# One-hots of the routing stage as whole-tile broadcast compares in half width, with the key projections and the shared expert moved around them

## The diff under test

The eight pairs of one-hot instructions of a tile become three: a compare of 8 x 64 elements, a compare of 8 x 128 elements (each of two tensors in f16, one of them repeated along the last axis), and a scaling of the first by the token number. `low` and `high` are f16 in place of f32. The spread's result lies in the bank `lg` in place of `up`. PE turns all of the context first, then computes latent keys, shared expert block 0 and rotated keys ahead of the positions, and shared expert blocks 1 to 3 and the down part behind them, between the first spreads. ACT and POOL follow this order. A hunk with two more semaphores and one that splits a method of the keys into two are left out here.

```diff
@@ -868,7 +868,8 @@
         idx = sb("idx", [P, NT, K0], U32)
         at = sb("at", [P, NT * K0], U32)
         low_u, high_u = sb("low_u", [P, NT * K0], U32), sb("high_u", [P, NT * K0], U32)
-        low, high = sb("low", [P, NT * K0]), sb("high", [P, NT * K0])
+        low, high = sb("low", [P, NT, K0], F16), sb("high", [P, NT, K0], F16)
+        onee = [sb(f"onee{i}", [P, K0, E0], F16) for i in range(2)]
         onec = [sb(f"onec{i}", [P, K0, CAP], F16) for i in range(NH)]
         ev = [sb(f"ev{i}", [P, K0, E0], F16) for i in range(NH)]
@@ -999,7 +1000,7 @@
             def spread(t):
                 pe.wait_ge(hot_done, t + 1)
                 for k in range(K0):
-                    mm = pe.matmul(up[:, 0, 0:E0], onec[t % NH][:, k, :], ev[t % NH][:, k, :],
+                    mm = pe.matmul(lg[:, 0, :], onec[t % NH][:, k, :], ev[t % NH][:, k, :],
                                    start=(t == 0 and k == 0), stop=(t == NT - 1 and k == K0 - 1),
                                    skip_group_check=True)
                 mm.then_inc(spread_done, 1)
@@ -1011,31 +1012,36 @@
                 if f:
                     logits_of(f - 1)
             logits_of(FILLS - 1).then_inc(logits_done, 1)
-            for b in range(4):
-                shared_up(b)
-                fill(True, AHEAD_CTX + b)
-            for f in range(AHEAD_CTX + 4, FILLS):
+            for f in range(AHEAD_CTX, FILLS):
                 fill(True, f)
             pe.wait_ge(turned_out, 2 * FILLS)
+            for q in range(4):
+                keys.latent_keys(pe, q)
+            shared_up(0)
+            for q in range(4):
+                keys.rotated_keys(pe, q)
             positions()
+            shared_up(1)
+            shared_up(2)
+            spread(0)
+            shared_up(3)
             pe.wait_ge(shd_done, 1)
+            pe.wait_ge(keys.raw_out, 8)
             for p in range(NT // 2):
+                if p % 2 == 0:
+                    spread(1 + p // 2)
                 shared_down(p)
-            for t in range(4):
-                keys.latent_keys(pe, t)
+            pe.wait_ge(sh_out, NT // 2)
+            for t in range(5, 7):
                 spread(t)
-            pe.wait_ge(sh_out, NT // 2)
-            for t in range(4, 8):
-                keys.rotated_keys(pe, t - 4)
+                keys.key_products(pe, t - 5)
+            for t in range(7, 9):
                 spread(t)
-            for t in range(8, 10):
-                keys.key_products(pe, t - 8)
+                keys.query_products(pe, t - 7)
+            for t in range(9, 13):
                 spread(t)
-            for t in range(10, 12):
-                keys.query_products(pe, t - 10)
-                spread(t)
-            for t in range(12, 16):
-                keys.output_products(pe, t - 12)
+                keys.output_products(pe, t - 9)
+            for t in range(13, 16):
                 spread(t)
 
         @block.scalar
@@ -1056,15 +1062,22 @@
             act.wait_ge(logits_done, 1)
             act.activation(score[:], lg[:], ACT.Sigmoid).then_inc(score_done, 1)
             act.activation(tg_f[:], gate_f[:], ACT.Tanh).then_inc(tanh_done, 1)
-            for b in range(4):
+            def shared_inner(b):
                 act.wait_ge(up_done, b + 1)
                 if b >= 2:
                     act.wait_ge(h_done, b - 1)
                 act.activation(gate_h[b % 2][:], up[0:I0, 0, :], ACT.Silu).then_inc(silu_done, 1)
                 act.copy(up_h[b % 2][:], up[0:I0, 1, :]).then_inc(silu_done, 1)
-                turned_fill(True, AHEAD_CTX + b)
-            for f in range(AHEAD_CTX + 4, FILLS):
+
+            for f in range(AHEAD_CTX, FILLS):
                 turned_fill(True, f)
+            for q in range(4):
+                keys.copy_latent(act, q)
+            shared_inner(0)
+            for q in range(4):
+                keys.copy_rotated(act, q)
+            for b in range(1, 4):
+                shared_inner(b)
             for p in range(NT // 2):
                 act.wait_ge(down_done, p + 1)
                 if p >= NS:
@@ -1079,21 +1092,24 @@
             pool.tensor_scalar(minus[:], ident[:], -float(CAP), None, ALU.mult).then_inc(tables_done, 1)
             pool.wait_ge(tanh_done, 1)
             pool.tensor_scalar(shd_g[:], shd[:], tg_f[0:I0, 0:1], None, ALU.mult).then_inc(shd_done, 1)
-            for b in range(4):
+            def shared_inner(b):
                 pool.wait_ge(silu_done, 2 * b + 2)
                 pool.tensor_tensor(hT[:, b * 512:(b + 1) * 512], gate_h[b % 2][:], up_h[b % 2][:], ALU.mult
                                    ).then_inc(h_done, 1)
+
+            shared_inner(0)
+            for q in range(4):
+                keys.rotate(pool, q)
+            shared_inner(1)
             pool.wait_ge(sel_done, 1)
             pool.tensor_tensor(wt[:], score[:], selb[:], ALU.mult).then_inc(chosen, 1)
-            keys.rotate(pool, 0)
-            keys.rotate(pool, 1)
+            shared_inner(2)
+            shared_inner(3)
             pool.wait_ge(wsum_done, 1)
             pool.tensor_scalar(wsum[:], wsum[:], SCALE0, tg_f[:, 0:1], ALU.mult, ALU.mult).then_inc(scaled, 1)
             pool.wait_ge(scaled, 1)
             pool.tensor_tensor(wt[:], wt[:], wsum[:].unsqueeze(2).to_broadcast([P, NT, E0]), ALU.mult
                                ).then_inc(wt_done, 1)
-            keys.rotate(pool, 2)
-            keys.rotate(pool, 3)
             pool.wait_ge(wt_done, 1)
 
         @block.vector
@@ -1163,19 +1179,21 @@
             link(dve.tensor_scalar(at[:], every, float(CAP - 1), None, ALU.add))
             dve.tensor_scalar(low_u[:], at[:], CAP - 1, None, ALU.bitwise_and)
             link(dve.tensor_scalar(high_u[:], at[:], 7, None, ALU.logical_shift_right))
-            dve.tensor_copy(low[:], low_u[:])
-            link(dve.tensor_copy(high[:], high_u[:]))
+            dve.tensor_copy(low[:].rearrange("p t k -> p (t k)"), low_u[:])
+            link(dve.tensor_copy(high[:].rearrange("p t k -> p (t k)"), high_u[:]))
             dve.wait_ge(tables_done, 3)
 
             def one_hots(t):
                 if t >= NH:
                     dve.wait_ge(spread_done, t - NH + 1)
-                for k in range(K0):
-                    n = t * K0 + k
-                    dve.tensor_scalar(ev[t % NH][:, k, :], iota_e[:], high[:, n:n + 1], tok[:, t:t + 1], ALU.is_equal,
-                                      ALU.mult)
-                    ins = dve.tensor_scalar(onec[t % NH][:, k, :], iota_h[:], low[:, n:n + 1], None, ALU.is_equal)
-                ins.then_inc(hot_done, 1)
+                dve.tensor_tensor(onee[t % 2][:], iota_e[:].unsqueeze(1).to_broadcast([P, K0, E0]),
+                                  high[:, t, :].unsqueeze(2).to_broadcast([P, K0, E0]), ALU.is_equal
+                                  ).then_inc(onee_done, 1)
+                dve.tensor_tensor(onec[t % NH][:], iota_h[:].unsqueeze(1).to_broadcast([P, K0, CAP]),
+                                  low[:, t, :].unsqueeze(2).to_broadcast([P, K0, CAP]), ALU.is_equal)
+                dve.wait_ge(onee_done, t + 1)
+                dve.tensor_scalar(ev[t % NH][:], onee[t % 2][:], tok[:, t:t + 1], None, ALU.mult
+                                  ).then_inc(hot_done, 1)
 
             one_hots(0)
             dve.tensor_copy(idx[:].rearrange("p t k -> p (t k)"), every).then_inc(idx_done, 1)
```

More of the change, by code:

```diff
@@ L890, in routing @@
         mine_done = gs("r_mine")
-        hot_done = gs("r_hot")
+        onee_done, hot_done = gs("r_onee"), gs("r_hot")
         spread_done = gs("r_spread")
@@ L1189, in _ @@
             dve.wait_ge(spread_done, NT)
-            link(dve.tensor_copy(slot_ids[:], up[:, 0, 0:E0]))
+            link(dve.tensor_copy(slot_ids[:], lg[:, 0, :]))
 NX = 8
@@ L1562, in output_products, with copy_latent, copy_rotated @@
         mm.then_inc(self.bp_mm, 1)
+    def copy_latent(self, act, q):
+        act.wait_ge(self.kT_mm, q + 1)
+        act.copy(self.kT[:, q * 512:(q + 1) * 512], self.banks[q % 2]).then_inc(self.kT_done, 1)
+    def copy_rotated(self, act, q):
+        act.wait_ge(self.rope_mm, q + 1)
+        for n in range(2):
+            act.copy(self.raw[n][:, q * 512:(q + 1) * 512], self.banks[2 * (q % 2) + n]).then_inc(self.raw_out, 1)
     def copies(self, act):
         banks = self.banks
[L1566 to L1572, removed]
         for n in range(2):
```

## What the kernel has to compute

```
topk_idx, topk_w = _route(x, router_weight, e_bias)      # 4 of 8 groups, then 8 of 64 experts
oh = jax.nn.one_hot(flat_e, E, dtype=jnp.int32)
pos = jnp.cumsum(oh, axis=0) - oh                        # place of a token in its expert's buffer
p = jnp.minimum(pos, CAP - 1)
buf = jnp.zeros((E, CAP, H), x.dtype).at[flat_e, p].add(x[rows] * valid[:, None])
...
out = moe_out + _shared_mlp(x, sh_gate, sh_up, sh_down)  # silu(x @ sh_gate) * (x @ sh_up) @ sh_down
...
kv_c = kv @ W_kvc          # layer 1's latent keys, from the context alone
k_rope = _rope(kv_c @ W_kr)
```

## Where the time went without the edit

| what | value |
|---|---|
| time, median of 3 (lowest to highest) | 1077.88 us (1076.09 to 1078.82) |
| profiled execution: time, span | 1073.7 us, 1071.9 us |
| mean granted clock of PE | 0.908 |
| busy share of the span: PE, DVE, ACT, POOL | 80%, 67%, 44%, 51% |
| routing stage's first DVE work, first PE work of the experts | 363.14 us, 485.04 us |
| selection finished by DVE (start and length of its last step) | 403.01 us, 1.22 us |
| position matmuls, first start and last start (0.82 us long) | 405.36 us, 408.63 us |
| first one-hot | 415.23 us |
| matmuls of the shared expert's down part | 409.29 us, 7.50 us long |
| a rotation of keys on POOL (three operations of 512 f32) | 1.09, 1.09 and 1.26 us |

### Its profile

The page is one execution under the profiler, slowest core; times in us unless marked ns, Lnnn a source line. Parts: engine busy times, 40 slices in busy tenths (PEclk is TensorE's granted clock), DMA queues, the critical chain, the costliest instruction groups (busy, mean ns, idle before and its releaser), DMA issues. The chain is left out here.

```text
span 1071.9 us, 22067 instructions
## 1 busy us (share of the span) xinstructions
PE 861.0 (80%) x6483; PEld 579.8 (54%) x6483; DVE 717.2 (67%) x1898; ACT 472.5 (44%) x964; POOL 547.3 (51%) x683
## 2 busy tenths in 40 slices
PE   1588888888888797758996278999999996999970
PEld 0344444444443554347885256767767675769850
DVE  5378888887886359985776455777777745454334
ACT  1056666666667333214664033645555453213320
POOL 0654453544530021508883747777777521077770
PEclk9979999999999689568998588999999998699995
DMA  4700101010000105328997373344545301123337
GB/s 146 258 17 28 32 21 40 20 29 31 21 22 18 66 29 165 117 78 257 325 346 228 101 217 105 92 90 85 96 82 92 58 7 38 42 70 103 99 100 248
DMA packets 93548, 107.77 MB, mean 101 GB/s; under 512 B 22508, under 2 KB 84101, under 8 KB 93125
## 3 DMA queue, kind: packets, MB, share of 16 engines
q1 hardware_dynamic: 66885, 58.90, 17.8%
q0 software_dynamic: 12960, 35.41, 13.8%
q10 hardware_dynamic: 13632, 12.59, 3.4%
HBM read 77.81 MB, written 26.67 MB: 97 GB/s over the span
## 5 line engine op out<-in xcount | busy, mean ns | idle before, releaser
L715 DVE TENSOR_REDUCE a_top<-a_mx 128x2 f32<-128x512 f32 x256 | 170.3, 683 | 40.3 <-PE a_mx L481 38.7
L635 ACT ACTIVATE a_prob<-a_sc 128x512 f32<-128x512 f32 x256 | 151.4, 602 | 99.2 <-PE a_sc L490 98.6
L1950 POOL DMA_INDIRECT b_rows<-d_y,b_ix x128 | 137.3, 1073 | 53.2 <-issue 31.7
L490 PE MATMUL a_sc<-a_qkT 50*128 50x256 bf16 x512 | 95.2, 277 | 15.4 <-DVE a_top L715 13.1
L481 PE MATMUL a_mx<-a_qkT 48*128 48x256 bf16 x512 | 97.9, 284 | 11.3 <-DVE a_qkT L707 8.3
L543 PE MATMUL a_pv<-a_prob,a_va 128*32 128x256 f32 x1024 | 79.2, 393 | 2.5 <-ACT a_prob L635 0.8
L1771 PE MATMUL b_pb<-b_qc,constants 96*128 96x128 f32 x512 | 70.1, 296 | 11.9 <-ACT b_qn L1881 7.2
L357 POOL TENSOR_TENSOR a_ra<-a_qkv,c_cos 128x256 f32<-128x256 f32 x16 | 11.6, 725 | 130.5 <-DVE a_qkv L702 130.5
L1771 PEld LDWEIGHTS b_pb<-b_qc,constants 96*128 96x128 f32 x512 | 64.8, 206 | 16.8 <-ACT b_qn L1881 9.6
L1304 POOL DMA_INDIRECT e_x<-d_xn,e_ids x64 | 66.1, 1033 | 10.9 <-POOL e_ids L1296 10.5
L490 PEld LDWEIGHTS a_sc<-a_qkT 50*128 50x128 bf16 x512 | 29.9, 94 | 69.7 <-DVE a_top L715 28.0
(11 more groups left out here) (325 smaller groups left out, 2124.3 us busy)
## 6 DMA issues: line engine op xcount, KB each, us to landing
e_gu<-in_gu SPq DMA_DIRECT2D x48, 176.0 KB
d_y<-e_y ACTq DMA_DIRECT2D x64, 128.0 KB
e_dn<-in_dn SPq DMA_DIRECT2D x48, 88.0 KB
ahead_gu<-in_gu SPq DMA_DIRECT2D x16, 176.0 KB
ln_x<-in_x SPq DMA_DIRECT2D x4, 512.0 KB, 5.0
a_xn<-x_all SPq DMA_DIRECT2D x16, 128.0 KB
a_cx<-in_ctx SPq DMA_DIRECT2D x16, 128.0 KB, 2.2
constants<-in_wo SPq DMA_DIRECT2D x1, 2048.0 KB
```

What stands on the lines that cost most here:

```text
L490: mm = pe.matmul(sc[h % 2][:, c, :], t[rows, 1, h // 2, c, :], t[rows, 0, h // 2, :, :], start=True, stop=True)
L635: act.activation(prob[h % NPROB][:], sc[h % 2][:], ACT.Exp, scale=float(HD0) ** -0.5).then_inc(exp_done, 1)
L715: dve.tensor_reduce(top[tl.par][:, h // 2, h % 2, :], mx[h % 2][:], AX.X, ALU.max).then_inc(max_done, 1)
L1950: pool.indirect_dma_start(rows[tl.par][:, k, :], None, y_in, bass.IndirectOffsetOnAxis(ap=ix[tl.par][:, k:k + 1], axis=0), bounds_check=NO ...
```

## Measured

New time over old: 0.9915, so faster.

| | before | after |
|---|---|---|
| time, median of 6 (lowest to highest) | 1078.2 us (1073.05 to 1080.83) | 1067.93 us (1065.15 to 1071.09) |
| ratio of the times, 95% interval | | 0.9915 (0.9885 to 0.9944) |
| profiled execution: span, mean clock of PE | 1071.9 us, 0.908 | 1065.9 us, 0.919 |

The change made the kernel 0.85% faster, 9.2 us by the ratio. The profiled executions lie 6.0 us apart, and the routing stage is 6.06 us shorter: it began 1.91 us later in the profile of after, and what follows it took 1.9 us less. The next table so counts every time from the stage's first DVE instruction. The end is the first transfer that the next stage issues.

What follows compares the result with a forecast made beforehand. DVE was taken to bound the routing stage. Cheaper tiles remove 15 us, stalls stay near 11, so DVE ends near 462; the weight loads then end the stage near 464 instead of 478, 13 us less: 1065 us, range 1056 to 1073.

Steps and rivals of the forecast that it cites:

- What bounds the stage before: Routing stage, first one-hot to last spread: DVE bounds it at 2.95 us a tile, and PE waits for it.
- The price of a tile: One-hots on DVE: compares about 0.6 and 1.15 us, scaling 0.25, 2.0 us a tile; removes 16 x 0.95 = 15 us.
- The delay of the first one-hot: Routing stage's start: keys and one shared block ahead of the positions bring the first one-hot about 1.5 us later.
- DVE's end, with 11 us of stalls: Routing stage: rotations partly leave the one-hots' time, products enter it; stalls stay near 11 us, DVE ends near 462.
- The start of the loads: Weight loads, behind the down part: begin near 437 us, not 418.9, land near 464 and end the stage, 13 us less.
- the slower side: DVE's longer instructions hold POOL back; loads slip to 454, stage ends near 481, time 1081 us; chance of slower 0.04.
- The number: Whole kernel: 1065 us, 1056 to 1073; about 1058 if compares run at double rate; chance of faster 0.91.

Runs made afterwards that it cites:

- half-width form: The kernel before with only the change's one-hot code, `low` and `high` in f16: 1056.52 us (0.9827); timed again unchanged, 1060.81 us (0.9858).

## Review

### Why the prediction came out as it did

**Main cause.** The kernel became 0.85% faster (1078.2 to 1067.9 us) because DVE, which set the end of the routing stage, builds a tile's one-hots with three instructions in 2.00 us in place of sixteen in 2.95 us. With this alone, in the old order, the kernel took 1056.5 us and, timed again, 1060.8 us (ratios 0.9827 and 0.9858, 15 to 19 us saved). Put on top of that, the new order of the other engines gave 6 to 9 us back: it begins the loads of the first experts' weights 25 us later, and the stage ends about 29 us after they begin, behind these loads and the stores of the keys in the same queue. With only the shared expert put ahead of the first spreads on PE the loads began 12.6 us earlier, the stage ended 12.0 us earlier and the kernel took 1056.2 us (0.9807).

**What bounds the stage before: right.** DVE was said to bound it at 2.95 us per tile; cheaper tiles alone brought 15 to 19 us, and 12 us (1064.2 us, 0.9887) in a form with `low` and `high` in f32, whose compares are as long.

**The price of a tile: right.** 2.0 us was forecast, with no double rate for the compares since one operand repeats an element along the last axis; measured 0.68, 1.21 and 0.34 us long, 2.00 us apart. With the 1024-element compare laid out so that no operand does that, it took 0.68 us. The Trainium skill has this rule (Vector Engine (DVE) Microarchitecture Reference, 5.1 Performance modes): one element read again and again as an input of a two-source operation with 2-byte operands ran at the single rate, a row read again and again at the double one. The trace agrees, with 1.21 and 0.68 us. Half width brought nothing that shows: with `low` and `high` in f32 the compare took 1.22 us and the stage 102.6 us, as in one profile of the half-width form.

**The delay of the first one-hot: mis-sized in one profile.** 1.5 us was forecast; the profile of after shows 3.6 us (55.7 against 52.1 from the stage's start), but three other kernels with the new order (with the one-hots of before, with the shared expert first, with the other layout of the compare) show 52.7 to 53.8, 0.6 to 1.7 us. The rest goes with PE's clock: from 380 to 390 us it was at half (0.50, the 1.2 GHz level) in this profile, and at 0.87 on the mean in that of before and at 0.86 to 0.99 in those three, so mostly at 2.4 GHz.

**DVE's end, with 11 us of stalls: right in its result, by errors that cancel.** It was forecast near 462 us; the table was copied at 463.0. The first one-hot came at 420.70 us, 5.5 us later than before where 1.5 was forecast (1.9 of it because this profile's whole stage began later). The stalls were smaller: 41.7 us from the first one-hot to the last spread's matmuls (420.70 to 462.36), less 32 us for 16 tiles and 1.6 us for the weight sums (430.00 to 431.62), leaves 8 us, 5.3 of them in the first tile.

**The start of the loads: the step that was mis-sized.** The prediction named the loads as the new limit, said that they begin near 437 us, need 27 us with the key stores and end the stage at 464, for a gain of 13 us (its own numbers, 478 less 464, make 14). They began at 445.8, 9 us later, needed 28.9 us, and the stage ended at 474.7; 1.9 of the 9 us are the stage's later start. It let the down part stand behind shared blocks and four spreads, but named no wait for the first tile there. In fact the first spread waited for the first tile's one-hots, which lost their turns to POOL and took 7.3 us in place of 2; PE stood idle for 7.02 us with the last shared block behind that spread; and it then ran this block in 5.14 us in place of 3.67, with its clock at half (0.50 from 428 to 431 us) after the idle time. The way that the prediction gave for the slower side is a relative of this: there DVE's longer instructions hold POOL back and the loads slip to 454 us. Here it was mainly POOL that held DVE back, and with it PE, and they slipped to 446.

**The number: right in part by luck.** With the mechanism right, the stage in the profile gained only 6.1 us of the 13 forecast. The times gained 9.2 us by the ratio. What makes up the difference is not shown; single executions scatter by some 8 us. This, and a range as wide as 1056 to 1073 us, left 1067.9 us close to the forecast 1065.

**Where the rest went.** With the one-hots of before, the new order alone brought 3 us (1073.3 us, 0.9971): between the first one-hot and the table's copy DVE needed 57.3 us in place of 62.2, in one profile of each, with fewer rotations on POOL beside it. So the order seems of use to DVE, and costs by the loads. With DVE done 6.9 us earlier still, by the other layout of the slot compare, the time did not move (1066.9 us), and the stage ended 14.7 us after DVE's last work.

### What to carry to other kernels

When a change frees the engine that bounds a stage, ask next what the stage's last transfer waits for, and follow that back through the order of every engine: work that some transfer needs should not stand behind work that waits for the slow engine. Moving work away from the bounding engine's busy time is worth only what the next limit leaves; measured by its parts, this change was worth more without its second half. Look at each broadcast operand's last axis before counting on half width: repeating single elements there kept the compare of 1024 elements at 1.2 us in f16 as in f32, and without it the f16 compare took 0.68 us.

### What the runs showed of the hardware that I had not expected

A waiting DVE instruction lost its turn twice. The first tile's slot compare, 1.21 us long when alone, is recorded from 422.32 to 426.68 us. If it worked for its 1.21 us at the end, it began to work at about 425.5 us (an estimate from these two numbers), after two POOL instructions (421.81 to 423.52 and 423.48 to 425.59 us), the second recorded as starting later than the compare. With the shared expert put first on PE the same compare again took 4.36 us. Beside rotations, in the kernel with only the one-hots changed, it lost less each time: 2.29 us for 1.21, 1.57 for 0.68, 1.18 for 0.34. The Trainium skill (SBUF — State Buffer, "Who interferes with whom") says that a DVE instruction with two inputs in SBUF contends with a GpSimd instruction that reads SBUF, and that such contention is an exclusive lock. The trace agrees with a full block (4.36 us for 1.21), and in it the turn after the first went to POOL again, though the compare was already waiting.

PE's clock came back from half to full at different moments of the same work: in the kernel with only the one-hots changed, the mean clock from 380 to 390 us was 1.00 in one profile and 0.50 in the next, and with it the first one-hot lay at 48.7 or 54.0 us of the stage. At the stage's end 2.3 us of these 5.3 were left (100.4 and 102.6 us). Single times of this kernel scatter by some 8 us (1056.3 to 1064.4), which is nearly as much as the whole change brought; how much of that is the clock, the runs do not show.
